# Causal attention of one layer: operands turned in fp32 and split afterwards, row maxima as one stream, the output projection inside the next unit

**Trace summary.** The page is one execution under the profiler, slowest core; times in us unless marked ns, Lnnn a source line. Parts: engine busy times, 40 slices in busy tenths (PEclk is TensorE's granted clock), DMA queues, the critical chain, the costliest instruction groups (busy, mean ns, idle before and its releaser), DMA issues. The chain is left out here.

```text
span 2004.6 us, 57953 instructions
## 1 busy us (share of the span) xinstructions
PE 1454.1 (73%) x22962; PEld 987.9 (49%) x22962; DVE 1251.3 (62%) x2551; ACT 712.8 (36%) x1366; POOL 614.8 (31%) x815
## 2 busy tenths in 40 slices
PE   3924455555545079997998798888885689799996
PEld 2822344444444034444444444443335678699975
DVE  5885865675822377776777677767714575455476
ACT  1325333332221115553555355535442311155510
POOL 1644235354533321232222222222000156400075
PEclk9965555555555569999999999999986599799998
DMA  5012000000000900201030103010007524234344
GB/s 107 0 84 86 3 5 26 4 4 26 4 25 4 278 5 20 65 2 45 2 65 2 45 2 65 2 44 2 2 12 270 177 90 142 97 120 122 106 149 130
DMA packets 84158, 122.32 MB, mean 61 GB/s; under 512 B 8982, under 2 KB 72790, under 8 KB 82198
## 3 DMA queue, kind: packets, MB, share of 16 engines
q1 hardware_dynamic: 68992, 94.26, 15.4%
q0 software_dynamic: 6144, 16.79, 2.6%
q10 hardware_dynamic: 8774, 7.64, 1.4%
HBM read 62.95 MB, written 55.71 MB: 59 GB/s over the span
## 5 line engine op out<-in xcount | busy, mean ns | idle before, releaser
L1049 DVE TENSOR_REDUCE nmax<-psum 128x1 f32<-128x512 f32 (+3 forms) x768 | 400.4, 554 | 139.8 <-PE psum L925 77.1
L1027 ACT ACTIVATE p<-psum 128x256 f32<-128x256 f32 (+7 forms) x512 | 331.1, 651 | 325.6 <-PE psum L888 171.1
L922 PE MATMUL psum<-ks,qs 96*128 96x512 bf16 (+3 forms) x768 | 257.0, 347 | 59.4 <-DVE nmax L1049 49.5
L888 PE MATMUL psum<-qs,ks 99*128 99x512 bf16 (+3 forms) x768 | 229.1, 334 | 11.4 <-issue 6.0
L922 PEld LDWEIGHTS psum<-ks,qs 96*128 96x128 bf16 x768 | 74.2, 98 | 273.5 <-DVE nmax L1049 237.3
L908 PE MATMUL psum<-p,vg 128*32 128x512 f32 (+3 forms) x1536 | 167.2, 505 | 0.7 <-ACT p L1027 0.7
L849 POOL COPY vg<-vn 128x512 f32<-128x512 f32 x16 | 9.8, 613 | 493.7 <-PE psum L908 493.0
L581 ACT COPY wu<-psum 32x512 f32<-32x512 f32 x128 | 73.7, 576 | 236.2 <-PE psum L474 233.9
L1358 PE MATMUL psum<-xt_parts,ws 128*128 128x512 f32 x576 | 146.8, 405 | 2.2 <-DVE lg L1598 2.2
L1294 POOL DMA_INDIRECT rows<-y_slots,slot x64 | 62.7, 979 | 197.8 <-DMA y_slots<-rows 176.3
L1358 PEld LDWEIGHTS psum<-xt_parts,ws 128*128 128x128 f32 x576 | 108.4, 195 | 25.6 <-DVE lg L1598 2.6
(11 more groups left out here) (218 smaller groups left out, 2943.9 us busy)
## 6 DMA issues: line engine op xcount, KB each, us to landing
x_slots<-zero SPq DMA_DIRECT2D x1, 9088.0 KB, 33.7
rows<-x_slots SPq DMA_DIRECT2D x71, 128.0 KB, 2.2
y_slots<-rows SPq DMA_DIRECT2D x71, 128.0 KB, 1.7
acc<-x_dram SPq DMA_DIRECT2D x16, 512.0 KB, 5.2
x<-in_L_attn_x_dram SPq DMA_DIRECT2D x16, 256.0 KB, 12.8
q_dram<-q SPq DMA_DIRECT2D x1, 4096.0 KB, 11.1
kb_dram<-q SPq DMA_DIRECT2D x4, 1024.0 KB, 3.9
v_dram<-q SPq DMA_DIRECT2D x4, 1024.0 KB, 4.9
```

The costliest lines, as they stand in the source:

```text
L888: last = nc.tensor.matmul(out[:, a:z], k, m.qs[0:SROWS, now + j, a:z], start=True, stop=a != P * kt)
L922: last = nc.tensor.matmul(out, m.qs[0:QROWS, after + j, P * t:P * t + P], m.ks[0:QROWS, after + j, a:z], start=True, stop=not diagonal)
L1027: nc.scalar.activation(m.p[:, 4 * (kt % 2) + j, P * kt:N], scores(j)[:, P * kt:N], ACT.Exp).then_inc(m.v_exp, 1)
L1049: nc.vector.tensor_reduce(m.nmax[:, a // 512, t, j:j + 1], bank(6 + i % 2)[:, 0:z - a], AX, ALU.max, negate=True).then_inc(m.m_max, 1)
```

**Old kernel.**

| | before |
|---|---|
| time, median of 3 (range) | 2010.51 us (2004.81 to 2015.98) |
| the profiled execution, time / span | 2006.41 us / 2004.6 us |
| TensorE busy | 1454.1 us (73%) |
| VectorE busy | 1251.3 us (62%) |
| ScalarE busy | 712.8 us (36%) |
| GpSimd busy | 614.8 us (31%) |
| first and last exponential of attention | 750.0 us, 1485.2 us |
| first load of attention issued | 658.02 us |

**Task.**

```python
q = (x @ Wq).reshape(b, n, H, HD)
k = _l2norm((x @ Wk).reshape(b, n, H, HD))
v = (x @ Wv).reshape(b, n, H, HD)
beta = 2.0 * jax.nn.sigmoid(x @ Wb)
q = _rope(q)
k = _rope(k)
v, _state = _kernel_regression(k, v, beta)
k = k * beta[..., None]
scores = jnp.einsum('bqhd,bkhd->bhqk', q, k) * HD ** (-0.5)
scores = jnp.where(jnp.tril(jnp.ones((n, n), bool)), scores, -jnp.inf)
attn = jax.nn.softmax(scores, axis=-1)
out = jnp.einsum('bhqk,bkhd->bqhd', attn, v).reshape(b, n, d)
return out @ Wo
```

**Change tried.** The operands are no longer stacked on chip in bf16 and turned. Half a sequence's q or k (a job: 8 heads, 128 columns) is turned in fp32, copied to SBUF, split there into its three bf16 terms, and stored to DRAM; twelve transfers per unit then load the term rows straight into the operands of a unit, of which three are kept. The maxima become 38 pieces per unit: where tiles are 128 or 256 wide, up to four heads share one bank, one mask matmul and one reduction. They are spread over all the steps by the work of the steps, 16 of them a unit ahead. Scores of the narrow tiles are grouped in the same way, so that a unit has 22 steps in place of 32. GpSimd splits the maxima, ScalarE copies the sums and the maxima rows. The eight output tiles of a sequence are spread over the steps of the first unit of the next sequence, and share PSUM banks 6 and 7 with the maxima and the turned jobs, two banks in turn. The loop over the sequences is unrolled. The masks are loaded ahead of the zero fill of x_slots, and the maxima rows go from SBUF to SBUF. New code, cut (the old code is in the kernel above):

```diff
+def pieces_of_maxima():
+
+    pieces = []
+    for t in range(NQ):
+        for part, a, z in ((0, 0, min(512, P * t + P)), (1, 512, P * t + P)):
+            if z <= a:
+                continue
+            n = max(1, 512 // (z - a)) if z - a in (P, 2 * P) else 1
+            for j in range(0, 4, n):
+                pieces.append((t, part, j, n, a, z))
+    return pieces
...
+U = NB * NG
+PIECES = pieces_of_maxima()
+NP = len(PIECES)
+EARLY = 16
+SCORES = [(kt, j, 1) for kt in range(4) for j in range(4)] + [(4, 0, 2), (4, 2, 2), (5, 0, 2), (5, 2, 2), (6, 0, 4),
+                                                              (7, 0, 4)]
+STEPS = len(SCORES)
+VALUES = {5: ((0, 0),), 6: ((0, 1),), 9: ((1, 0),), 10: ((1, 1),), 13: ((2, 0),), 14: ((2, 1),),
+          17: ((3, 0), (3, 1)), 19: ((4, 1),), 21: ((5, 1),)}
+LAST_VALUES = {0: 6, 1: 7}
+FIRST_COLUMN = {kt: (0 if kt < 4 else 512) for kt in range(NQ)}
+STRIDE = {4: 512, 5: 512, 6: 256, 7: 128}
+MAX_COUNT = NP + 1
+PART_OPS = 5
+SPLIT_OPS = 5
...
+READ_STEP = 1
+PREP_STEPS = (2, 3)
+
...
+def maxima_at(u, step):
+
+    if step < 0:
+        return [(0, i) for i in range(EARLY)]
+    found = []
+    for n in range(NP):
+        if step_at((n + 0.5) / NP) == step:
+            unit, i = (u + 1, EARLY + n) if n < NP - EARLY else (u + 2, n - (NP - EARLY))
+            if unit < U:
+                found.append((unit, i))
+    return found
...
+    def at(kind, a, b):
+        return bank(BANK_OF[kind, a, b])
+
+    def buffer(step):
+        return flat(m.psum[:, 2 * (step % 2):2 * (step % 2) + 2, :])
+
+    def score_view(step):
+        kt, j, n = SCORES[step]
+        if n == 1:
+            return buffer(step)[:, P * kt:N].unsqueeze(1)
+        return buffer(step)[:, 0:n * STRIDE[kt]].rearrange("p (i c) -> p i c", i=n)[:, :, 0:N - P * kt]
+
+    sums = flat(m.psum[:, 4:6, :])
...
+    def split(engine, job):
+
+        raw, parts, done = m.raw[:, job % 2], m.parts[:, job % 2], m.q_split[job % 2]
+        n = SPLIT_OPS * (job // 2)
+        engine.wait_ge(m.q_raw, 2 * job + 2)
+        if job >= 2:
+            engine.wait_ge(m.q_st[job % 2], 16 * (job // 2))
+        for k in range(3):
+            engine.tensor_copy(parts[:, k], raw).then_inc(done, 1)
             n += 1
-        for t in term[k][1:]:
-            engine.tensor_copy(stack[:, :, :, t, :], out).then_inc(done, 1)
...
+            engine.wait_ge(done, n)
+            if k < 2:
+                engine.tensor_tensor(raw, raw, parts[:, k], ALU.subtract).then_inc(done, 1)
+                n += 1
+                engine.wait_ge(done, n)
...
+            def load_operands(unit):
+                half = unit // NG * 2 + unit % NG // 2
+                for op in range(2):
+                    sp.wait_ge(m.q_st[op], 16 * (half + 1))
+                if unit >= 3:
+                    sp.wait_ge(m.v_s, STEPS * (unit - 2))
+                for op, operand, parts in ((0, m.qs, Q_PARTS), (1, m.ks, K_PARTS)):
+                    heads = m.part_dram[2 * half + op, 64 * (unit % 2):64 * (unit % 2) + 64] \
+                        .rearrange("(j d) n t -> n d j t", d=HD)
+                    for t in range(TERMS):
+                        sp.dma_start(operand[HD * t:HD * t + HD, unit % 3], heads[parts[t]]) \
+                            .then_inc(m.q_op[unit % 2], 16)
+
+            def send_maxima(unit):
+                sp.wait_ge(m.m_rows, unit + 1)
+                for j in range(4):
+                    sp.dma_start(m.qs[QROWS:SROWS, unit % 3, j, :], m.mrows[3 * j:3 * j + 3, :]).then_inc(m.m_in, 16)
...
+            def parts(unit):
+                low = m.nmax[:, unit % 2, 0]
+                n = PART_OPS * unit
+                pool.wait_ge(m.m_max, MAX_COUNT * (unit + 1))
+                if unit:
+                    pool.wait_ge(m.m_t, unit)
+                for k in range(3):
+                    nc.gpsimd.tensor_copy(m.mparts[:, :, :, k], low).then_inc(m.m_part, 1)
+                    n += 1
+                    pool.wait_ge(m.m_part, n)
+                    if k < 2:
+                        nc.gpsimd.tensor_tensor(low, low, m.mparts[:, :, :, k], ALU.subtract).then_inc(m.m_part, 1)
+                        n += 1
+                        pool.wait_ge(m.m_part, n)
...
+            def maximum(unit, i):
+                t, part, j0, n, a, z = PIECES[i]
+                free("max", unit, i)
+                if i == 0:
+                    pe.wait_ge(m.q_op[unit % 2], 16 * TERM_LOADS * (unit // 2 + 1))
+                out = at("max", unit, i)[:, 0:n * (z - a)].rearrange("p (i c) -> p i c", i=n)
+                diagonal = z == P * t + P
+                for j in range(n):
+                    last = nc.tensor.matmul(out[:, j], m.qs[0:QROWS, unit % 3, j0 + j, P * t:P * t + P],
+                                            m.ks[0:QROWS, unit % 3, j0 + j, a:z], start=j == 0,
+                                            stop=not diagonal, skip_group_check=True)
+                if diagonal:
+                    last = nc.tensor.matmul(out[:, :, z - a - P:z - a], m.ident16[:], m.mask_qk[:, 0:n, :],
+                                            start=False, stop=True, skip_group_check=True)
+                last.then_inc(m.m_s, 1)
...
+            def score(unit, step):
+                kt, j0, n = SCORES[step]
+                if STEPS * unit + step >= 2:
+                    pe.wait_ge(m.v_exp, STEPS * unit + step - 1)
+                if step == 0:
...
+                else:
+                    each = 512 // STRIDE[kt]
+                    for first in range(0, n, each):
+                        for j in range(first, first + each):
+                            nc.tensor.matmul(out[:, j], m.ks[0:SROWS, unit % 3, j0 + j, P * kt:P * kt + P],
+                                             m.qs[0:SROWS, unit % 3, j0 + j, P * kt:N], start=j == first, stop=False,
+                                             skip_group_check=True)
+                        last = nc.tensor.matmul(out[:, first:first + each, 0:P], m.ident16[:],
+                                                m.mask_kq[:, 0:each, :], start=False, stop=True,
+                                                skip_group_check=True)
+                last.then_inc(m.v_s, 1)
+
...
+            def values(unit, kt, piece):
+                a, z = max(512 * piece, P * kt), 512 * piece + 512
+                done = [s for s in range(STEPS) if SCORES[s][0] == kt][-1]
+                pe.wait_ge(m.v_exp, STEPS * unit + done + 1)
+                if kt == 0 and piece == 0:
+                    pe.wait_ge(m.v_vg, unit + 1)
+                    if unit:
+                        pe.wait_ge(m.v_read, unit)
+                for j in range(4):
+                    last = nc.tensor.matmul(sums[32 * j:32 * j + 32, a:z], m.vg[:, unit % 2, kt, j, :],
+                                            m.p[:, 4 * (kt % 2) + j, a:z], start=kt == 0,
+                                            stop=kt == 4 * piece + 3)
+                if piece == 1:
+                    last.then_inc(m.v_o, 1)
...
+            for u in range(-1, U + 1):
+                q = u // NG - 1
+                if u == U:
+                    pe.wait_ge(m.v_exp, STEPS * U)
+                for step in range(STEPS):
+                    pieces = maxima_at(u, step)
+                    if 0 <= u < U:
+                        score(u, step)
+                    for unit, i in pieces[:1]:
+                        maximum(unit, i)
+                    if u >= 1 and step in LAST_VALUES:
+                        values(u - 1, LAST_VALUES[step], 1)
+                    if step == PARTS_STEP and u + 1 < U:
+                        maxima_parts(u + 1)
+                    if step in PREP_STEPS and 0 <= u < U - NG:
+                        prepare(u + NG, PREP_STEPS.index(step))
+                    if tile_at(u, step, TURN_STEP) is not None:
+                        turn(q, tile_at(u, step, TURN_STEP))
+                    if tile_at(u, step, ON_STEP) is not None:
+                        turn_back(q, tile_at(u, step, ON_STEP))
+                    if tile_at(u, step, PROJECT_STEP) is not None:
+                        project(q, tile_at(u, step, PROJECT_STEP))
+                    if 0 <= u < U:
+                        for kt, piece in VALUES.get(step, ()):
+                            values(u, kt, piece)
+                    for unit, i in pieces[1:]:
+                        maximum(unit, i)
...
+            def read_sums(unit):
+                seq, g = divmod(unit, NG)
+                act.wait_ge(m.v_o, NQ * (unit + 1))
+                if g == 0 and seq:
+                    act.wait_ge(m.o_t, NQ * seq)
+                nc.scalar.copy(m.ot[:, g, :], sums).then_inc(m.v_read, 1)
...
+            def reduce(unit, i):
+                t, part, j0, n, a, z = PIECES[i]
+                dve.wait_ge(m.m_s, NP * unit + i + 1)
+                if i == 0 and unit >= 2:
```

(182 more changed lines are left out.)

394 lines of the change are left out of this document (169 added, 225 removed).

**Effect.** Change in run time: -6.8%.

The changed kernel takes 1872.41 us (median of four runs, 1871.93 to 1877.71) beside 2012.0 us of the kernel before: a ratio of 0.9316 (95% interval 0.9284 to 0.9348), by which it is some 138 us shorter. The profiled execution has a span of 1870.2 us, 134.4 us under the span before.

A forecast was written before the change was run, and what follows sets the result against it. Attention was taken as bound by the maxima's round trip, not by any engine at its peak. Three sequences' 165 us, some 10 from the last and 10 at the front made about 185 us less: 1825 us, range 1755 to 1890.

The forecast's parts named there:

- largest term: Three full sequences of attention, each 145 us in place of 200, were to give 3 x 55 = 165 us.
- Attention is bound by the round trip of the maxima: Attention: no engine at its peak sets the time; the maxima's weight loads sat 237.3 us behind reductions.
- the turns of operands that leave TensorE: In each attention unit, the bf16 turns of operands, some 5 us of TensorE, and their copies out go.
- the empty tail of a unit: End of an attention unit, where no maxima ran; the change was to empty this tail, with no separate size given.
- the serial output: Output phase of each sequence, some 18 us, which the change was to fill.
- 33 us a unit: An attention unit: some 27 us of TensorE's work, and with waits on the two shared banks 33 us.
- 13 us per output: A sequence's eight output tiles: 12 us were nothing to wait, 13 us with waits on the two shared banks.
- 200 us a sequence before: Attention in the kernel before: two windows of 100 us hold one sequence, 200 us.
- The ends: Front of attention: 10 us gained, a 46.4 us wait for masks going; last sequence: some 10 us, its output staying serial.
- the fear that the first maxima rows queue behind the zero fill: Front of attention: the first maxima rows can queue behind the zero fill; counted within the 10 us gained there.

**Why the prediction was right, and where its terms were off.**

The prediction was 1825 us with a range of 1755 to 1890; the kernel takes 1872.41 us, down from 2012.0. Direction and range held, the centre was 47 us too low. That the range held is partly luck. Its largest term, three sequences that each were to go from 200 to 145 us, was to give 165 us; they gave 87.2 (from the first copy of sums to the first of the last sequence, 582.6 us before and 495.4 after). The last sequence and what follows it, which gave some 30 us in place of 10, a front that gave 14.0 in place of 10, and 3.1 us that the change didn't touch made up for part of it.

- **The main cause of the gain is that the row maxima of a unit (four heads of one sequence) go through VectorE in 38 pieces in place of 48, each piece one filling and one reduction of a PSUM bank.** Put alone into the kernel before, the grouping took the time from 2001.58 to 1943.67 us (ratio 0.9714) and a unit from 42.4 to 38.9 us; taken alone out of the changed kernel, it raised the time to 1933.99 us and a unit from 36.2 us to 39.0 where the granted clock stayed at 1.00, and to 40.2 to 40.7 where it fell to 0.96. Either way it is some 60 of the 138 us. A piece costs VectorE a fixed part whatever its width (0.69 us for 512 columns, 0.42 us for 256), and costs TensorE a wait whenever neither of the two banks has come free: in one unit of the kernel before its weight loads waited 28 times behind reductions, 14.7 us, and 22 times, 10.4 us, with the grouping put in alone. With ten more pieces in the changed kernel TensorE's work in a unit (the matmuls' streaming times, by their spacing in the timeline where nothing waits) stayed at 29.5 us and its waiting rose from 6.4 to 9.4 at a clock of 1.00. The Trainium skill, "VectorE: DVE Perf Modes", section "Side-by-side: where the cycles go for N=2048 bf16", gives about 150 cycles of start-up for an instruction, 0.16 us by an estimate from its 0.96 GHz; the two durations leave 0.15 us, and agree.
- **"Attention is bound by the round trip of the maxima": right for the kernel before.** But the prediction drew the gain from elsewhere, from the turns of operands that leave TensorE, the empty tail of a unit and the serial output. With seven eighths of the turns and their copies taken out of the kernel before, the time fell from 2009.16 to 1991.24 us. In its profiled execution, the slowest of four, TensorE had 3.2 us less work in a unit, but a unit got only 1.3 to 1.6 us shorter where the granted clock stayed at 1.00; TensorE then waited for the maxima rows to come back from DRAM, 11.7 us in nine unit starts, and in units where the clock fell (0.96, 0.89) little or nothing was gained. The changed kernel, which sends the rows from SBUF to SBUF, shows no such wait. With the maxima packed again into the first three quarters of the steps, a unit of the changed kernel rose from 36.2 to 37.6 us only.
- **"33 us a unit": measured 36.2.** The waiting was guessed well (6 us; it is 6.4). The work was mis-sized: 27 us assumed, 29.6 measured. A block of value matmuls of 512 columns holds TensorE for 0.99 us where 0.86 was taken, though the kernel before already had 0.99 (a block at 959.55 us, the next matmul at 960.54 us); the 12 blocks of a unit, 4608 columns, are 9.3 us in place of 7.7. The fp32 turns that replace the old ones, 0.85 us, weren't in the sum.
- **"13 us per output": measured 18.9 to 21.7.** The 12 us of TensorE's work were right, but I added 1 us for waits. A unit with output waits about 15 us in place of 6.4; three more kinds of work share the two banks there, but that the banks are the reason was not shown by a run. With all tiles in one block a unit with output takes 58.0 to 59.1 us in place of 55.1 to 57.9, so placing them between the steps hides 2.7 to 2.8 us a sequence where both kernels had a clock of 1.00.
- **"200 us a sequence before": 194.5** (three units of 42.4 to 42.6 and one of 67.1). It was read from two windows of 100 us; I also put 18 us to its output, which adds 24.7.
- **The ends.** The front gave 14.0 us where 10 were counted; the fear that the first maxima rows queue behind the zero fill held, with 10.5 us from the copied rows to the first exponential. The last sequence gave more than 10 us: its last three intervals between units fell from 112.0 to 89.5 us, and its output, though still serial, went from 22.5 to 15.6 us. The staggered order of its tiles is what counts there: in block order, with the same six banks, it took 22.6 us.
- **What is left of the changed unit.** With every reduction halved in length a unit still takes 35.1 us, so what bounds it now is mostly TensorE's own 29.6 us. Of the other waits one was read from the timeline, not tested by a run: once a unit TensorE waits for a bank that ScalarE frees only when it has copied the maxima rows, and that copy stands among its exponentials; its weight load sat idle 1.55 us for it. The timeline of the changed kernel there:

```profile
833.53 0.98 ACT L1194 COPY mrows<-psum 12x1024 bf16<-12x1024 bf16 x1
...
834.56 0.10 PEld L1044 LDWEIGHTS psum<-ks,qs 96*128 96x128 bf16 x1 [1.55 <-ACT mrows L1194]
```

Of the 6.2 us by which a unit shrank, grouping is 2.8 (taken out) to 3.5 (put in alone), spreading 1.4, and the turns, taken out alone, 1.3 to 1.6: together 5.5 to 6.5, an estimate only, since these figures come from runs of two kernels. Three parts were not run by themselves: the grouped scores (22 steps in place of 32), the copies that moved to ScalarE and GpSimd, and the maxima that end early. Before, the last reduction of a unit starts at 868.95 us and the next unit's first score at 877.17 us, 8.2 us later; after, the maxima rows are copied at 833.53 us, 13 us before the unit's sums. With the maxima packed into the first three quarters, 16 pieces were still a unit ahead, so what that lead is worth stays open.

**What to carry to other kernels.**

Where an in-order engine hands pieces to another over two buffers, count the round trips before the work: ten fewer in a unit were worth 3.5 us by themselves, while 3.2 us of work taken from the waiting engine alone were worth half of that or less: it then waited for the next thing it needed. Read the granted clock of each unit before two units are compared: with one head to a piece, and with most of the turns taken out, units were up to 1.7 and 5.5 us longer at a lower clock than at 1.00. Filling the gaps of a busy stream with serial work gains only as much as that work has waits of its own: an output of 24.7 us alone still cost 19 to 22 us inside a unit that had 6.4 us of waiting to give.

**What the runs showed of the hardware that was not expected.**

- A reduction of a PSUM bank costs the same whether it gives one result a row or four. Reductions of the changed kernel between 732 and 749 us, VectorE's timeline:

```profile
732.80 0.69 DVE L1229 TENSOR_REDUCE nmax<-psum 128x4 f32<-128x512 f32 x1 [0.53 <-PE psum L1048]
...
739.42 0.69 DVE L1229 TENSOR_REDUCE nmax<-psum 128x2 f32<-128x512 f32 x1 [0.74 <-PE psum L1048]
...
748.95 0.69 DVE L1229 TENSOR_REDUCE nmax<-psum 128x1 f32<-128x512 f32 x1 [0.85 <-PE psum L1044]
```

- Units repeat almost exactly while the granted clock stays at 1.00: the plain intervals of the changed kernel in its first two sequences are 36.19 to 36.20 us, so differences of a tenth of a us between two kernels' units can be read from a single profile. With one head to a piece they took 38.97 and 38.98 us at 1.00, and 40.2 to 40.7 at 0.96.
- Less work for TensorE went with a lower clock: with seven eighths of the turns out of the kernel before, it waited 3.0 us for a DMA at 874.2 us, the clock fell to 0.50 for 3.4 us, and that unit took 46.3 us at a mean clock of 0.89 where another took 40.85 at 1.00. The kernel before has 1.00 in most of its plain units.
